# The correlation of a decoder block computed with the inverse matrix held in TensorE, then copied and turned, in a reordered tile pipeline

## The diff under test

`pe_corr` is split. The inverse matrix becomes the held operand and the 512 channels of one sequence stream through it, once for each sequence, into the upper and the lower 64 partitions of bank MISC. ScalarE copies the bank to a new tile `ct`, and TensorE turns it, four blocks of 128x128, into bank CORR. The ranking on VectorE now waits for the turn. To make room in MISC the expert's product goes to bank GATHER. The order of the pieces is new on all five engines, and one stage deeper (on VectorE two).

```diff
-    FORWARD, BACKWARD, QUERY, LAGS, TURN_H, EXPERT, GATHERED = range(7)
-    emptied = (ku_copied, psame, prod, lag_copied, h_copied, fin_done, x3_done)
+    FORWARD, BACKWARD, QUERY, LAGS, TURN_H, EXPERT, GATHERED, CORRELATION = range(8)
+    emptied = (ku_copied, psame, prod, lag_copied, h_copied, fin_done, x3_done, corr_copied)
...
-        misc += [(EXPERT, v - 4)] * (0 <= v - 4 < TT) + [(TURN_H, v - 3)] * (0 <= v - 3 < TT) + [(LAGS, v - 1)] * (1 <= v - 1 < TT)
+        misc += [(TURN_H, v - 4)] * (0 <= v - 4 < TT) + [(CORRELATION, v)] * (1 <= v < TT) + [(LAGS, v - 2)] * (1 <= v - 2 < TT)
...
-        inverse += [(GATHERED, v - 2)] * (0 <= v - 2 < TT)
+        inverse += [(EXPERT, v - 5)] * (0 <= v - 5 < TT) + [(GATHERED, v - 3)] * (0 <= v - 3 < TT)
...
         pe.wait_ge(prod, t + 1)
+        if t == 0:
+            pe.wait_ge(hmul_done, 2 * NG * NCH - 1)
+        wait_for_last(pe, misc, CORRELATION, t)
+        for s in range(2):
+            mm = nc.tensor.matmul(ps[s * L:(s + 1) * L, MISC], spec[:, INV, 0:L], pp[:, b, s], start=True, stop=True)
+        mm.then_inc(corr_ready, 1)
+
+    def act_corr(act, t, b):
+        act.wait_ge(corr_ready, t + 1)
+        if real(t - 1):
+            act.wait_ge(corr_turned, t - 1)
+        nc.scalar.copy(ct[:, b], ps[:, MISC]).then_inc(corr_copied, 1)
+
+    def pe_turn_corr(pe, t, b):
+
+        pe.wait_ge(corr_copied, t + 1)
         if real(t):
             pe.wait_ge(exp_done, t)
-        else:
-            pe.wait_ge(hmul_done, 2 * NG * NCH - 1)
         for j in range(KT):
-            for s in range(2):
-                mm = nc.tensor.matmul(ps[:, CORR, j * P + s * L:j * P + (s + 1) * L],
-                                      pp[:, b, s, j * P:(j + 1) * P], spec[:, INV, 0:L],
-                                      start=True, stop=True)
-        mm.then_inc(corr_ready, 1)
+            ch = slice(j * P, (j + 1) * P)
+            mm = nc.tensor.transpose(ps[:, CORR, ch], ct[:, b, ch], eye[:])
+        mm.then_inc(corr_turned, 1)
...
-        dve.wait_ge(corr_ready, t + 1)
+        dve.wait_ge(corr_turned, t + 1)
...
-                if a := at(2):
+                if a := at(4):
                     pool_cross(pool, *a[:2])
-                if a := at(2):
+                if a := at(3, 1):
+                    pool_divide(pool, *a[:2])
+                if a := at(4):
                     pool_pow(pool, *a[:2])
-                if a := at(0, 1):
-                    pool_divide(pool, *a[:2])
-            slots(pool, piece, 2)
+            slots(pool, piece, 4)
```

More of the change, by code:

```diff
@@ L184, in build @@
     xq = two("xq")
+    ct = two("ct")
     pp = two("pp", (2, D))
@@ L1192, in pe_expert @@
         pe.wait_ge(wh_copied, t + 1)
-        wait_for_last(pe, misc, EXPERT, t)
-        nc.tensor.matmul(ps[:, MISC], wht[:, b], eb[:], start=True, stop=True).then_inc(expert, 1)
+        wait_for_last(pe, inverse, EXPERT, t)
+        nc.tensor.matmul(ps[:, GATHER], wht[:, b], eb[:], start=True, stop=True).then_inc(expert, 1)
     def act_expert(act, t, b):
@@ L1205, in dve_final @@
             dve.wait_ge(out_s[b], 16 * h)
-        nc.vector.tensor_tensor(fin[:, b], x3[:, b], ps[:, MISC], ALU.add).then_inc(fin_done, 1)
+        nc.vector.tensor_tensor(fin[:, b], x3[:, b], ps[:, GATHER], ALU.add).then_inc(fin_done, 1)
     def sp_store(sp, t, b):
@@ L1464, in _ @@
                             act_normalise_x2(act, t, t)
+            act_corr(act, 0, 0)
             act_exp_top(act, 0, 0)
@@ L1469, in piece @@
             def piece(at):
+                if a := at(1, 1):
+                    act_corr(act, *a[:2])
+                if a := at(0, 2):
+                    act_normalise_x2(act, *a[:2])
+                if a := at(2, 1):
+                    act_exp_top(act, *a[:2])
+                if a := at(3, 1):
+                    act_lags(act, *a[:2])
+                if a := at(2, 1):
+                    act_exp(act, *a[:2])
                 if a := at(3):
+                    act_w(act, *a[:2])
+                if a := at(5):
+                    act_expert(act, *a[:2])
+                if a := at(4):
                     act_normalise_x3(act, *a[:2])
-                if a := at(-2, 2):
-                    act_normalise_x2(act, *a[:2])
-                if a := at(3):
+                if a := at(4):
                     act_turn_h(act, *a[:2])
-                if a := at(0, 1):
-                    act_exp_top(act, *a[:2])
                 if a := at(-2, 3):
                     act_ku(act, a[0])
-                if a := at(1, 1):
-                    act_lags(act, *a[:2])
-                if a := at(3):
-                    act_expert(act, *a[:2])
-                if a := at(0, 1):
-                    act_exp(act, *a[:2])
-                if a := at(1):
-                    act_w(act, *a[:2])
-            slots(act, piece, 3)
+            slots(act, piece, 5)
         @block.vector
@@ L1769, in _ @@
                     pe_down(pe, *last, 3)
+                    if g == NG - 1 and c == 3:
+                        pe_turn_corr(pe, 0, 0)
             pe_down(pe, NG - 1, 0, NCH - 1, 0)
@@ L1779, in piece @@
                     pe_q(pe, *a[:2])
-                if a := at(2):
-                    pe_w(pe, *a[:2])
+                if a := at(5):
+                    pe_turn_wh(pe, *a[:2])
+                if a := at(1, 1):
+                    pe_turn_corr(pe, *a[:2])
+                if a := at(5):
+                    pe_expert(pe, *a[:2])
                 if a := at(4):
-                    pe_expert(pe, *a[:2])
+                    pe_turn_h(pe, *a[:2])
+                if a := at(-2, 3):
+                    pe_ku(pe, *a)
                 if a := at(0, 1):
@@ L1786, in piece @@
                 if a := at(3):
[L1787 to L1789 removed]
+                    pe_gather(pe, *a[:2], 0)
                 if a := at(3):
+                    pe_gather(pe, *a[:2], 1)
+                if a := at(2, 1):
+                    pe_lags(pe, *a[:2])
+                if a := at(4):
                     pe_route(pe, *a[:2])
                 if a := at(2):
[L1793 to L1800 removed]
+                    pe_w(pe, *a[:2])
+            slots(pe, piece, 5)
     st.close()
```

102 lines of the change are left out of this document (46 added, 56 removed).

## The program it belongs to

```python
x = x + attn_ffn(layernorm(x))                       # linear layers with 4 bit weights and adapters
x = x + autocorrelation(layernorm(x), ctx, ctx)
x = x + experts(layernorm(x))                        # one of 8, chosen by the largest logit

def autocorrelation(Q, K, V):                        # per sequence and channel, over the 64 positions
    corr = ifft(fft(q) * conj(fft(k))).real
    w, idx = top_k(corr, 8)                          # int(2 * log(64)) = 8
    w = softmax(w)
    out = sum over i of w[i] * v[min(idx[i] + pos, 63)]
```

## Baseline

| | |
|---|---|
| median of 3 runs | 814.45 us (813.24 to 821.21) |
| the profiled execution | 818.46 us |
| its span, first to last instruction | 816.2 us |
| PE busy | 764.9 us, 94% |
| PE weight loads busy | 553.3 us, 68% |
| DVE busy | 571.7 us, 70% |
| ACT busy | 411.4 us, 50% |
| POOL busy | 243.4 us, 30% |
| chain that ended last | PE 67%, DVE 24%, issue 3%, ACT 3%, DMA 1%, POOL 1% |

### Its profile

The page is one execution under the profiler, slowest core; times in us unless marked ns, Lnnn a source line. Parts: engine busy times, 40 slices in busy tenths (PEclk is TensorE's granted clock), DMA queues, the critical chain, the costliest instruction groups (busy, mean ns, idle before and its releaser), DMA issues.

```text
span 816.2 us, 10572 instructions
## 1 busy us (share of the span) xinstructions
PE 764.9 (94%) x3384; PEld 553.3 (68%) x3384; DVE 571.7 (70%) x1291; ACT 411.4 (50%) x743; POOL 243.4 (30%) x196
## 2 busy tenths in 40 slices
PE   3979999999999999999999999999997989999975
PEld 1335778778888888888888888887774545455532
DVE  5997874667897377567647738652347799999983
ACT  7784743565755355355344535521124456666541
POOL 0001221023453342342433334231111433333341
PEclk9999999999999999999999999999999799999997
DMA  7374210012323022112203201120250554556401
GB/s 220 133 257 127 68 52 1 1 39 67 114 78 104 14 89 79 39 39 85 84 14 103 79 14 65 39 73 1 64 127 8 126 143 117 147 145 156 123 26 39
DMA packets 31285, 67.26 MB, mean 82 GB/s; under 512 B 4800, under 2 KB 5184, under 8 KB 31232
## 3 DMA queue, kind: packets, MB, share of 16 engines
q1 hardware_dynamic: 31232, 66.60, 28.1%
HBM read 45.61 MB, written 4.19 MB: 61 GB/s over the span
## 4 chain that ended last, share of the span: by engine, by line
PE 67%; DVE 24%; issue 3%; ACT 3%; DMA 1%; POOL 1%; SPq 0%; DVEq 0%; POOLq 0%; ACTq 0%
PE ps L666 19%; PE ps L668 19%; PE ps L667 19%; DVE mark L1021 3%; DVE pp L976 2%; DVE wl L1064 2%; DVE top L1000 2%; PE ps L896 1%; DVE pc L1097 1%; DVE st L836 1%; PE ps L637 1%; DVE fin L1206 1%; DVE stats L535 1%; DVE x L1128 1%; PE ps L1119 1%
## 5 line engine op out<-in xcount | busy, mean ns | idle before, releaser
L666 PE MATMUL ps<-x_hi,w_hi 128*128 128x512 f32 x448 | 176.2, 393 | 0.1
L668 PE MATMUL ps<-x_hi,w_lo 128*128 128x512 f32 x448 | 174.7, 390 | 0.0
L667 PE MATMUL ps<-x_lo,w_hi 128*128 128x512 f32 x448 | 174.4, 389 | 0.0
L782 POOL TENSOR_TENSOR h_lo<-hf,h_hi 128x512 fp32r<-128x512 f32 x56 | 74.0, 1321 | 244.5 <-ACT h_hi L777 244.4
L791 DVE TENSOR_TENSOR acc<-acc,ps 128x512 f32<-128x512 f32 x112 | 76.3, 684 | 73.4 <-PE ps L668 73.4
L770 DVE TENSOR_TENSOR hf<-hf,ps 128x512 f32<-128x512 f32 x56 | 38.4, 686 | 87.0 <-PE ps L668 87.0
L666 PEld LDWEIGHTS ps<-x_hi,w_hi 128*128 128x128 f32 x448 | 84.1, 188 | 21.6 <-issue 4.0
L523 POOL TENSOR_TENSOR w_lo<-wt,w_hi 128x512 fp32r<-128x512 f32 x42 | 62.4, 1486 | 113.8 <-ACT w_hi L516 113.8
L668 PEld LDWEIGHTS ps<-x_hi,w_lo 128*128 128x128 f32 x448 | 84.1, 188 | 18.0
L667 PEld LDWEIGHTS ps<-x_lo,w_hi 128*128 128x128 f32 x448 | 84.2, 188 | 17.3
L666 PE MATMUL ps<-w_hi,h_hi 128*128 128x512 f32 x224 | 87.9, 392 | 1.9 <-DVE acc L717 1.4
(11 more groups left out here) (150 smaller groups left out, 1349.3 us busy)
## 6 DMA issues: line engine op xcount, KB each, us to landing
codes_sb<-in_codes SPq DMA_DIRECT2D x40, 256.0 KB, 3.0
scale_sb<-in_scale_rows SPq DMA_DIRECT2D x80, 128.0 KB, 2.9
kc<-ku SPq DMA_DIRECT2D x64, 128.0 KB, 2.4
kx<-ku SPq DMA_DIRECT2D x32, 256.0 KB, 3.8
lft<-in_lora_ft SPq DMA_DIRECT2D x14, 512.0 KB, 4.2
acc<-in_x SPq DMA_DIRECT2D x4, 1024.0 KB, 8.4
ctx<-in_ctx SPq DMA_DIRECT2D x16, 256.0 KB, 3.9
out<-fin SPq DMA_DIRECT2D x16, 256.0 KB, 3.8
```

Source lines behind the costliest of these rows:

```text
L666: nc.tensor.matmul(bank, hi, rhs_hi, start=start, stop=False)
L667: nc.tensor.matmul(bank, hi, rhs_lo, start=False, stop=False)
L668: return nc.tensor.matmul(bank, lo, rhs_hi, start=False, stop=stop)
L782: nc.gpsimd.tensor_tensor(h_lo[:, c % 2, i], hf[:, i], h_hi[:, c % 2, i].bitcast(F32), ALU.subtract).then_inc(hlo_done, 1)
```

## Forecast, written ahead of the run

VectorE (10.55 us per slot, with the `wl` stall) was taken as the bound, TensorE nearly full. Middle -9.4, start +5.7, end +2.9 sum to -0.8 us: 814.45 to 813.7 us, range 805 to 823.

## On the chip

The kernel now needs 0.53% less time.

| | before | after |
|---|---|---|
| median of 20 runs each, in turn on one chip | 817.73 us (813.24 to 822.88) | 813.72 us (811.80 to 815.03) |
| the profiled execution | 818.46 us | 812.52 us |
| its span | 816.2 us | 810.3 us |
| PE, DVE, ACT, POOL busy | 764.9, 571.7, 411.4, 243.4 us | 753.6, 563.3, 420.7, 242.3 us |

The ratio of the times is 0.9947, with a 95% interval of 0.9932 to 0.9962: faster by half a per cent, inside the 1% that the prediction called no change. The time is the predicted one, but by two errors that cancel: profile against profile the gain is 5.9 us where 0.8 were forecast, and the median of three runs, from which the forecast set out, lay 3.3 us under the median of twenty.

The account below looks back on a forecast made before the run.

Parts of the forecast that it names:

- The stall of `wl`: Steady slot, VectorE: `wl` no longer waits for GpSimd's `pn`, which is idle during it; 0.85 us less per slot.
- TensorE becomes the bound at 10.11: Steady slot: TensorE's work goes from 10.24 to 10.11 us and sets the slot, if its waits are covered.
- VectorE's 9.7: Steady slot: VectorE's work falls from 10.55 to 9.7 us once the 0.85 us stall goes.
- The cover that the prediction laid out at 0.5 us: Steady slot: `fin` frees the inverse's bank some 0.5 us before the gather wants it.
- Product 5 to 15: Middle of the tile pipeline, ten slots: 110.3 us before, 100.9 after, a gain of 9.4 us.
- The rival of the moved stall: VectorE's `na`, `nb`, `rs`, `nm` wait behind `pn`: 821.7 us with one wait per slot, 833 with two; chance 0.17.
- The start: Pipeline up to product 5: it comes at 670.4 instead of 664.77, a loss of 5.7 us; 1.2 if the clock stays up.
- a wait of ScalarE for the second correlation and its copies 2.5: Start, product 2 to 3: a 2.5 us term in a step of 10.7 us.
- 8 to 10 us: Start: each of two TensorE waits, before product 1 and before `ku` 6, halves the clock for this long.
- clock stays up: Rival: the two idle stretches at the start cause no clock fall; product 5 at about 666, 807.0 us; chance 0.25.
- The end: Product 15 to the end of the last `fin`: 41.5 us, bounds 39.4 and 44, from 38.6; a loss of 2.9 us.
- the anchor: Median of the earlier runs of the kernel before, 814.45 us, from which the forecast subtracted 0.8 us.

Follow-up runs that it names:

- experiment 1: The changed kernel with GpSimd's division `en` back ahead of the two `pn`, all else kept: 843.97 us, ratio 1.0325, slot 12.2 us.
- Experiment 2: The kernel before with only GpSimd's order changed, the two `pn` ahead of `en`, VectorE's order kept: 830.33 us, ratio 1.0169.
- experiments 10 to 12: Changed kernel with BN_STATS of `x3` halved, expert's product halved, both: 809.01, 814.75, 808.96 us; in the last a ring of waits over three engines takes 9.35 us.
- experiment 6: The changed kernel with unread products added on TensorE in waits at the start and in three late slots: 807.24 us, ratio 0.9880.
- experiment 3: The changed kernel with the old correlation of eight products, without the copy `ct` and its turn: 813.21 us, ratio 0.9945, slot 9.71 us.
- experiment 10: The changed kernel with VectorE's BN_STATS of `x3` over half of the channels, one run: 809.01 us, slot 9.35 to 9.45 us.
- experiment 8: The changed kernel with late 128x4 instructions moved behind `wl`, unread TensorE products, and GpSimd's `pn` held until `nm` is done: 805.33 us, ratio 0.9852.

## Looking back

### Why the prediction was right, and where it was not

**The stall of `wl`: right, with a cause too few.** It is gone in all 16 tiles, and GpSimd is idle during `wl`, as laid out. But GpSimd's new order is not needed for that: in experiment 1 it is undone and `wl` still takes 0.67 us, as VectorE's new order alone has both `pn` over by then. Experiment 2 has GpSimd's new order alone, and `wl` is short as well. Only the two orders together take the stall off `wl` without giving it to another instruction.

**The slot: a gain as forecast, mis-sized by 0.65 us.** The step that failed is "TensorE becomes the bound at 10.11". It took start-to-start distances of a kernel in which TensorE hardly waits as the cost of the pieces. Measured after: the turn of `xh` 0.52 for 0.66, the turn of `wl` 0.49 for 0.66, the turn of `wh` 0.16 for 0.26, the routing 1.03 for 1.12, the turn of `ct` 0.52 for 0.66, the pair 0.91 for 0.94. That is 0.67 less, and 10.11 - 0.67 = 9.44. The small pieces had, it seems, held waits too short to be listed. VectorE's 9.7 was also too long by 0.25; it has no gap in its 9.45, where a wait of some 0.3 us was to show TensorE as the bound. By experiments 10 to 12 it is VectorE that holds the slot at 9.46 (a lighter TensorE changes nothing), with TensorE at about 9.4 and the ring at 9.35 right below it. The cover that the prediction laid out at 0.5 us, `fin` ahead of the gather, is not there: the gather starts 0.14 us behind the end of `fin` in the steady slots.

**Product 5 to 15: a gain of 11.1 where 9.4 stood.** Ten slots of 9.46 would be 94.6; 4.65 us lie in the two slots behind product 5, where three tiny instructions waited and the clock fell. The rival of the moved stall was right on the mechanism, and the list of instructions that it named (`na`, `nb`, `rs`, `nm`) was one group short: it was the four of the late statistics, right behind them, that met `pn`. In the steady slot `nm` escapes by 0.02 us. What meeting it in every slot costs is shown by experiment 1: 30 us.

**The start: the step that failed most.** Product 5 came at 665.56, 0.8 us later than before, where 5.7 were forecast. Product 1 (627.23 for 627.8) and 2 (634.00 for 634.5) came as laid out, with the fall of the clock. Product 2 to 3 took 8.39 us, not 10.7: the term that failed is "a wait of ScalarE for the second correlation and its copies 2.5". ScalarE copied `ku` and `ct` and normalised from 636.23 to 638.5, while VectorE ranked and marked until 638.1, and `ex` started at 638.58: 0.5 us of that wait was left. Product 4 to 5 took 10.66, not 13.0: there the term is "8 to 10 us" of low clock. It lasted some 3.5 us, and the gather ran mostly at full clock (its first pair still took 1.41 us). These two are 4.65 of the 4.85 us. The rival "clock stays up" is refuted as it was put, since the clock fell both times; the second fall was shorter than laid out. The terms written out for three of these steps add up to 6.5, 10.55 and 12.85 us where 6.7, 10.7 and 13.0 were used, 0.5 us in all.

**The end: 43.0 for 41.5, inside its bounds.** The low clock cost 2.5 us, all of it in the last step: up to the turn of the last `xh` the drains of the changed kernel and of experiment 6 agree within 0.01 us. With the clock at 1.00 the drain took 40.5 us and held one `nm` of 1.13 us, and 40.6 was laid out for full clock with one such wait. The term mis-sized is the price of the fall, of which 41.5 took only a part.

**The sum.** -11.1 + 0.8 + 4.4 = -5.9 us in the profiled executions, for -0.8 forecast. These two executions lie apart by more than the medians, since that of before is 0.7 us over its median and that of after 1.2 under. The median came out at the forecast 813.7 because the anchor was low: of the three runs of before shown then, two were at 813 and 814, where 11 of the twenty lie at 816 to 820 and only five under 815. In medians the gain is 4.0 us, 3.2 more than forecast, and the anchor was 3.3 too low. So the number was right by two errors that cancelled; the class, within 1%, stands on the measured ratio.

### What to carry to other kernels

When an instruction with two SBUF inputs waits for GpSimd, list everything on VectorE that can stand beside each GpSimd instruction in the new order, the rare blocks too: a stall that is removed comes back on the smallest instructions if they slip by some hundredths of a microsecond. Run the order and the form of such a change apart: here the order brought the whole gain, and the lighter form returned 1.5 us in ten slots and cost 3.9 at the start once the clock was held up there; without that the two forms took the same time (experiment 3). And try unread products in TensorE's waits where a low clock lies beside the chain: here they took off 5.4 to 6.5 us, more than the change itself, 1.7 of it at the start and 2.5 in the last step.

### What the runs showed of the hardware that was not expected

- A series of tiny two-input instructions on VectorE can wait more than once. With GpSimd at work back to back each waited for one GpSimd instruction: 1.12, 1.19 and 0.97 us in a row, for 128x4 numbers. In the rows GpSimd's next instruction starts between two of VectorE's. The Trainium skill, "SBUF — State Buffer", section "SBUF: two separate sides", has the exclusive lock; these rows agree with it and give its price for a chain.
- A wait of TensorE does not tell by its length alone whether the granted clock falls. It fell beside waits of 3.72, 3.11 and 3.07 us in the changed kernel and of 2.23 in the kernel before; it stayed at 1.00 behind 3.21 us in experiment 6 and behind 2.02 in experiment 10. In experiment 1 one and the same wait of 2.48 us had a fall behind it at 730.95 and none at 718.71. A wait of 1.53 us passed without a fall at 642.62 in the changed kernel and stood beside one at 641.68 in experiment 6.
- The low clock lasted some 7, 3.5 and 3.5 us in the pipeline of the changed kernel, 11 from 799.0 to the end, and 20 at the start of experiment 3; the earlier trace rows show 9.5. It cost 1.2 us in the slot behind product 6 (10.66 for 9.46), 1.4 behind product 4 (10.66 for 9.22 in experiment 6) and 2.5 in the last step. In experiment 1 it cost nothing on balance: the slots with a fall were no longer than those without.
- The kernel before scatters with the clock. In its runs beside experiment 8 the two fastest executions, 812.8 and 813.3 us, had a mean granted clock of 0.988 and 0.987, and the other nine, 816.8 to 819.9, had 0.979 to 0.985. The changed kernel stays within 811.8 and 815.0. Three runs of before were too few for an anchor.
